# The last batch's cross-attention softmax in two halves of heads, gates in three parts, finer waits

## The edit

In step 15, batch 31's softmax is cut in two halves of 8 heads. DVE does maximum and subtract of the first half, then of the second, and only then x2 of batch 29; ACT takes the exp of the first half ahead of batch 30's three pT copies and that of the second behind them; DVE sums and inverts both halves and then divides the second half itself, while POOL divides the first. In every step POOL's division is three instructions instead of two (main keys of heads 0 to 7, of heads 8 to 15, other keys), each counted by `pn_done`; TensorE waits for each group of transposes by itself, and the weighted sum waits for each group's copy by itself instead of for the last. In the loop's steps `self_values` now comes before the x2 transposes on TensorE. In step 16, router batches 16 to 27 stand behind the last weighted sum instead of ahead of the last transposes, and gates are made in three parts (batches 0 to 15, 16 to 27, 28 to 31), the first of them ahead of the last residual on DVE and behind the last pT copies on ACT.

```diff
+DIVIDED = [(0, 0, HEADS // 2, 0, KEYS_MAIN), (HEADS // 2 * KEYS_MAIN, HEADS // 2, HEADS // 2, 0, KEYS_MAIN),
+           (HEADS * KEYS_MAIN, 0, HEADS, KEYS_MAIN, KEYS)]
+GATE_PARTS = [(0, 16), (16, B - 4), (B - 4, B)]
...
+        def last_divided(eng, half, done):
+            h, n = HEADS // 2 * half, HEADS // 2
+            for at_pn, a, b in ((h * KEYS_MAIN, 0, KEYS_MAIN), (HEADS * KEYS_MAIN + h * KEYS_REST, KEYS_MAIN, KEYS)):
+                eng.tensor_tensor(
+                    pn[:, 1, at_pn:at_pn + n * (b - a)].rearrange("p (h k) -> p h k", h=n),
+                    pc[:, 1, :].rearrange("p (h k) -> p h k", h=HEADS)[:, h:h + n, a:b],
+                    crcp[:, 1, h:h + n].unsqueeze(2).to_broadcast([P, n, b - a]), ALU.mult).then_inc(done, 1)
...
# POOL, step
-                    for at_pn, a, b in ((0, 0, KEYS_MAIN), (HEADS * KEYS_MAIN, KEYS_MAIN, KEYS)):
-                        i = pool.tensor_tensor(
...
-                    i.then_inc(pn_done, 1)
+                    for at_pn, h, n, a, b in DIVIDED:
+                        pool.tensor_tensor(
...
+                            crcp[:, e, h:h + n].unsqueeze(2).to_broadcast([P, n, b - a]), ALU.mult).then_inc(pn_done, 1)
...
-                if cross:
+                if first == PAIRS - 1:
+                    pool.wait_ge(last_rcp, 1)
+                    last_divided(pool, 0, last_pn_pool)
+                    second_power(p, 0)
+                elif cross:
                     divided(1)
                     second_power(p, 0)
...
# ACT, step
+                def last_weights(k):
+                    half = pc[:, 1, HK // 2 * k:HK // 2 * (k + 1)]
+                    act.wait_ge(last_sub, k + 1)
+                    act.activation(half, half, ACT.Exp).then_inc(last_exp, 1)
...
                 if post:
                     cross_pT(1)
+                if first == PAIRS:
+                    gates_exp(0)
...
+                if first == PAIRS - 1:
+                    last_weights(0)
                 if cross:
                     cross_pT(0)
+                if first == PAIRS - 1:
+                    last_weights(1)
...
-                if cross:
+                if cross and first < PAIRS - 1:
                     cross_exp(1)
...
# DVE, step
+                def last_shifted(k):
+                    if k == 0:
+                        wait(dve, s2_full, 2 * p + 2)
+                    s = last_part(k, PS[:, 0:3, :].rearrange("p a b -> p (a b)")[:, 0:HK])
+                    h = slice(HEADS // 2 * k, HEADS // 2 * (k + 1))
+                    link(dve.tensor_reduce(cmax[:, 1, h], s, AX.X, ALU.max))
+                    dve.tensor_tensor(last_part(k, pc[:, 1, :]), s, cmax[:, 1, h].unsqueeze(2).to_broadcast([P, HEADS // 2, KEYS]),
+                                      ALU.subtract).then_inc(last_sub, 1)
+
+                def last_sums(k):
+                    h = slice(HEADS // 2 * k, HEADS // 2 * (k + 1))
+                    dve.wait_ge(last_exp, k + 1)
+                    link(dve.tensor_reduce(csum[:, 1, h], last_part(k, pc[:, 1, :]), AX.X, ALU.add))
+                    dve.reciprocal(crcp[:, 1, h], csum[:, 1, h]).then_inc(last_rcp, 1)
...
                 if first == PAIRS:
-                    gates_shifted(0, B - 4)
+                    gates_shifted(0)
+                    gates_divided(0)
                 if post:
                     second_stats(p - 1, 1, 1 - parity)
...
-                if cross:
+                if first == PAIRS - 1:
+                    last_shifted(0)
+                    last_shifted(1)
+                elif cross:
                     cross_max(1)
                 if post:
                     second_norm(p - 1, 1, 1 - parity, nth - 1)
                 if first == PAIRS:
-                    gates_divided(0, B - 4)
-                if cross:
+                    gates_shifted(1)
+                    gates_divided(1)
+                if cross and first < PAIRS - 1:
                     cross_sub(1)
...
-                if cross:
+                if first == PAIRS - 1:
+                    last_sums(0)
+                    last_sums(1)
+                    dve.wait_ge(last_rcp, 2)
+                    last_divided(dve, 1, last_pn_dve)
+                elif cross:
                     cross_sum(1)
...
# TensorE, step
                 def cross_pT(q, e):
-                    wait(pe, pn_done, 2 * q + e + 1)
                     for g, (a, b) in enumerate(GROUPS):
                         name = ("P2T", e, g)
                         bank = unit(name)
+                        if first == PAIRS:
+                            if g != 1:
+                                pe.wait_ge(last_pn_pool, 1 + g // 2)
+                            if g:
+                                pe.wait_ge(last_pn_dve, g)
+                        else:
+                            wait(pe, pn_done, 3 * (2 * q + e) + g + 1)
...
-                    ring_wait_copied(pe, at, ("P2T", e, 2))
-                    if e == 0:
-                        wait(pe, rest_in[parity], 32 * (nth + 1 - parity))
                     for c in range(CH):
+                        if c % 4 == 0:
+                            ring_wait_copied(pe, at, ("P2T", e, c // 4))
+                        if c == 8 and e == 0:
+                            wait(pe, rest_in[parity], 32 * (nth + 1 - parity))
...
                 if post:
-                    if first == PAIRS:
-                        router(ROUTER_BATCHES[1], B - 4)
                     cross_pT(p - 1, 1)
...
                 if post:
                     cross_out(1, 1 - parity)
+                if first == PAIRS:
+                    pe.wait_ge(g_sub, 1)
+                    router(ROUTER_BATCHES[1], B - 4)
...
+                if prep and cross:
+                    self_values()
                 if post:
                     wait(pe, x2_done, 2 * (p - 1) + 2)
...
-                if prep and cross:
-                    self_values()
```

More of the change, by code:

```diff
@@ L386, in decoder_layer @@
         pn_done = sem("pn_done")
+        last_sub = sem("last_sub")
+        last_exp = sem("last_exp")
+        last_rcp = sem("last_rcp")
+        last_pn_pool = sem("last_pn_pool")
+        last_pn_dve = sem("last_pn_dve")
         smin_done = sem("smin_done")
@@ L647, in _ @@
                 sp.wait_ge(stored[k], 16 * PAIRS // 2)
-            sp.wait_ge(gates_done, 2)
+            sp.wait_ge(gates_done, 3)
             by_token = table.rearrange("(t b) d -> t b d", t=P)
@@ L739, in divided @@
                     wait(pool, crcp_done, 2 * p + e + 1)
[L740 to L745 removed]
+                    for at_pn, h, n, a, b in DIVIDED:
+                        pool.tensor_tensor(
+                            pn[:, e, at_pn:at_pn + n * (b - a)].rearrange("p (h k) -> p h k", h=n),
+                            pc[:, e, :].rearrange("p (h k) -> p h k", h=HEADS)[:, h:h + n, a:b],
+                            crcp[:, e, h:h + n].unsqueeze(2).to_broadcast([P, n, b - a]), ALU.mult).then_inc(pn_done, 1)
                 def second_power(q, e):
@@ L840, in set_up_units, with gates_exp @@
                         setup_copy(k, set_up)
+            def gates_exp(k):
+                a, z = GATE_PARTS[k]
+                act.wait_ge(g_sub, k + 1)
+                act.activation(gates[:, a:z, :], gates[:, a:z, :], ACT.Exp).then_inc(g_exp, 1)
             def copy(at, name, dst, src):
@@ L987, in step @@
                 if first == PAIRS:
-                    act.wait_ge(g_sub, 1)
-                    act.activation(gates[:, 0:B - 4, :], gates[:, 0:B - 4, :], ACT.Exp).then_inc(g_exp, 1)
+                    gates_exp(1)
             act.wait_ge(small_in, 16 * 2)
@@ L993, in _ @@
             attention_steps(act, step)
-            act.wait_ge(g_sub, 2)
-            act.activation(gates[:, B - 4:B, :], gates[:, B - 4:B, :], ACT.Exp).then_inc(g_exp, 1)
+            gates_exp(2)
             def copy_rows(e, h):
@@ L1085, in link, with gates_shifted @@
                 dve.wait_ge(chain, links[0])
-            def gates_shifted(a, z):
-                dve.wait_ge(logits_full, 1 if a == 0 else 2)
+            def gates_shifted(k):
+                a, z = GATE_PARTS[k]
+                dve.wait_ge(logits_full, k + 1)
                 logits = small[:, 0:B * E].rearrange("p (b e) -> p b e", e=E)
@@ L1093, in gates_shifted, with gates_divided @@
                                   ALU.subtract).then_inc(g_sub, 1)
-            def gates_divided(a, z):
-                dve.wait_ge(g_exp, 1 if a == 0 else 2)
+            def gates_divided(k):
+                a, z = GATE_PARTS[k]
+                dve.wait_ge(g_exp, k + 1)
                 link(dve.tensor_reduce(gsum[:, a:z], gates[:, a:z, :], AX.X, ALU.add))
@@ L1130, in cross_sum, with last_part @@
                     dve.reciprocal(crcp[:, e, :], csum[:, e, :]).then_inc(crcp_done, 1)
+                def last_part(k, t):
+                    return t.rearrange("p (h k) -> p h k", h=HEADS)[:, HEADS // 2 * k:HEADS // 2 * (k + 1), :]
```

(12 more changed lines are left out.)

## The computation

```python
scores = jnp.einsum('bhqk,bhsk->bhqs', q, k) * scale      # cross-attention
attn = jax.nn.softmax(scores, axis=-1)                    # over the 77 keys, per head
heads = jnp.einsum('bhqs,bhsv->bhqv', attn, v)
...
scores = jax.nn.softmax(xt @ Wr, axis=-1)                 # gates, 8 per token
G, idx = jax.lax.top_k(scores.T, k)                       # k = 1024 tokens for each expert
X_in = xt[idx]
h = jax.nn.gelu(jnp.einsum('ekd,edh->ekh', X_in, W1) + b1[:, None, :], approximate=False)
X_e = jnp.einsum('ekh,ehd->ekd', h, W2) + b2[:, None, :]
contrib = (G[..., None] * X_e).reshape(E * k, D)
```

## Baseline

| | |
|---|---|
| median of 3 runs | 601.22 us (598.22, 601.22, 603.19) |
| profiled execution, its own time | 600.97 us |
| its span in the trace | 598.9 us |
| TensorE busy over the span | 90% |
| DVE, ACT, POOL busy | 69%, 55%, 44% |
| attention ends, by the gate transposes | 371.45 us from the start |

### Its profile

One profiled execution on the slowest core, in us unless ns is written; L12 is line 12 of the kernel. 1 busy time (PEld: TensorE's weight loads), 2 busy tenths in 40 slices (PEclk: granted clock), 3 DMA queues, 4 the chain that ended last, 5 costly groups with the idle time before them and its releaser, 6 DMA issues.

```text
span 598.9 us, 11015 instructions
## 1 busy us (share of the span) xinstructions
PE 537.2 (90%) x3469; PEld 426.0 (71%) x3469; DVE 416.1 (69%) x996; ACT 331.2 (55%) x680; POOL 263.6 (44%) x328
## 2 busy tenths in 40 slices
PE   7899999999999999999999896998999999999300
PEld 6768888898888888788988684566677477667200
DVE  3685776787687677667876874788768764558683
ACT  3567676777767776777767532442432534443033
POOL 2123523434252444325242421002777777778673
PEclk9999999999999999999999998998999999999755
DMA  6034342233234113422321403900223352665552
GB/s 208 30 68 117 108 122 63 81 106 104 50 98 132 50 55 112 122 56 93 102 75 46 147 10 129 297 13 11 57 56 106 131 162 83 189 195 184 186 191 88
DMA packets 62149, 63.41 MB, mean 106 GB/s; under 512 B 11809, under 2 KB 48930, under 8 KB 61858
## 3 DMA queue, kind: packets, MB, share of 16 engines
q1 hardware_dynamic: 58096, 55.37, 30.2%
q0 software_dynamic: 3584, 7.58, 4.5%
q10 hardware_dynamic: 434, 0.02, 0.0%
HBM read 36.85 MB, written 26.08 MB: 105 GB/s over the span
## 4 chain that ended last, share of the span: by engine, by line
PE 76%; DVE 10%; ACT 5%; issue 3%; DMA 2%; POOL 2%; SPq 0%; POOLq 0%; ACTq 0%; DVEq 0%
PE PS L1519 17%; PE PS L1571 10%; PE PS L1549 9%; PE PS L1833 8%; PE PS L1855 7%; PE PS L1559 6%; PE PS L1746 4%; PE PS L1756 4%; PE PS L1612 2%; DVE pc L1332 2%; ACT shared L867 2%; DMA wheadsT<-in_W_K 1%; PE PS L1590 1%; PE PS L1603 1%; PE PS L1619 1%
## 5 line engine op out<-in xcount | busy, mean ns | idle before, releaser
L741 POOL TENSOR_TENSOR pn<-pc,crcp 128x1024 f32<-128x1024 f32 x64 | 78.5, 1247 | 144.1 <-DVE crcp L1130 144.1
L1006 ACT ACTIVATE shared<-PS,b1T 128x512 f32<-128x512 f32 x88 | 60.5, 687 | 86.0 <-PE PS L1746 49.8
L776 POOL DMA_INDIRECT shared<-table,idx x56 | 55.5, 991 | 64.6 <-DVE idx L1339 48.2
L1549 PE MATMUL PS<-shared,x1T 128*128 128x512 f32 (+1 forms) x192 | 72.5, 513 | 1.3 <-ACT x1T L882 1.0
L786 POOL DMA_INDIRECT spread<-pn,idx x56 | 61.3, 1094 | 17.1 <-issue 16.2
L1116 DVE TENSOR_REDUCE cmax<-PS 128x16 f32<-128x1232 f32 x32 | 46.1, 1441 | 27.2 <-PE PS L1549 26.6
L844 ACT ACTIVATE shared<-PS 128x308 f32<-128x308 f32 x120 | 47.6, 434 | 30.1 <-PE PS L1519 30.0
L1127 DVE TENSOR_REDUCE csum<-pc 128x16 f32<-128x1232 f32 x32 | 45.8, 1432 | 23.0 <-ACT pc L856 23.0
L1549 PEld LDWEIGHTS PS<-shared,x1T 128*128 128x128 f32 x192 | 34.9, 189 | 37.7 <-issue 35.3
L1833 PE MATMUL PS<-pT,w 128*128 128x512 f32 x112 | 53.6, 611 | 3.3 <-ACT pT L1001 3.3
L844 ACT ACTIVATE pT<-PS 128x512 f32<-128x512 f32 (+2 forms) x97 | 44.1, 526 | 20.6 <-PE PS L1559 20.5
(11 more groups left out here) (191 smaller groups left out, 1196.8 us busy)
## 6 DMA issues: line engine op xcount, KB each, us to landing
spread<-zeros SPq DMA_DIRECT2D x112, 128.0 KB, 1.8
shared<-spread SPq DMA_DIRECT2D x56, 256.0 KB, 4.1
xboth<-in_x SPq DMA_DIRECT2D x16, 256.0 KB, 2.6
w<-in_W SPq DMA_DIRECT2D x2, 1792.0 KB, 9.2
rest<-stage SPq DMA_DIRECT2D x56, 52.0 KB
table<-x SPq DMA_DIRECT2D x16, 128.0 KB, 1.9
fin<-table SPq DMA_DIRECT2D x1, 2048.0 KB, 19.7
out_x<-fin SPq DMA_DIRECT2D x8, 256.0 KB, 2.0
```

What stands on the lines that cost most here:

```text
L741: i = pool.tensor_tensor(pn[:, e, at_pn:at_pn + HEADS * (b - a)].rearrange("p (h k) -> p h k", h=HEADS), pc[:, e, :].rearrange("p (h k) -> ...
L776: pool.indirect_dma_start(xg[:, e % 3, h, :], None, table, bass.IndirectOffsetOnAxis(ap=idx[:, e, h:h + 1], axis=0)).then_inc(gathered[e % ...
L1006: act.activation(hid[:, c, 512 * h:512 * h + 512], PS[:, HID_BANKS[k % len(HID_BANKS)], :], ACT.Gelu, bias=b1T[:, bias:bias + 1]).then_inc ...
L1549: i = pe.matmul(PS[:, n, 0:b - a], x1T[:, e, :], A[:, 2 * A_SLOT[phase] + e, a:b], start=True, stop=True)
```

## A guess before measuring

The loop was taken as a gapless TensorE stream, the seam behind it as a chain of waits; 600.97 - 3.4 (chain) - 1.0 (clock) = 596.6, so 596.8 for the median, range 594.5 to 598.5, chance 0.60.

## On the chip

Change in run time: -0.76%.

Over 20 executions the changed kernel takes 598.38 us in the median (595.47 to 606.28), the kernel before, over 20, 602.45 (598.22 to 606.85), so 4.07 less; the ratio is 0.9924 [0.9898, 0.9949]. The same changed kernel timed again beside the experiments gave 0.9952 [0.9910, 0.9995]. The ratios leave out executions more than 1.5% above the fastest of the same kernel, which are 2 of these 20, 4 of the 12 of the repetition and none of the kernel before; the medians of all executions stand at 0.9932 and 0.9997. By the ratios 3 to 5 us are won, under one per cent; the shortest executions lie 2.75 us apart (595.47 against 598.22), in the repetition 2.67 (596.62 against 599.29).

What follows compares the result with a forecast made beforehand.

Steps and rivals of the forecast that it cites:

- The chain: Seam between attention and expert part: gate transposes at 368.09 instead of 371.45, -3.4 us, bounds 2.6 to 4.0.
- rival (a): Behind the seam the clock falls as before, so only the seam's 3.4 is won: 597.8 us; chance 0.17.
- (1): Weighted sum at 346.67 starts after the first of three pT copies, at 345.89: gain 0.78 us.
- (4): Last weighted sum, again by finer waits, starts at 359.83 instead of 363.12: gain 3.3 us.
- (2): Last batch's softmax halves: subtractions end at 352.82 and 354.36; TensorE waits about 1.1 for x2, giving back 0.3 to 0.4.
- (3): Last batch's division: pn whole at 357.6 instead of 360.87; transposes move from 360.93 to 358.43, so 2.5 us count.
- Rival (b): DVE, carrying halves, x2, sums and division in the seam, runs late and eats the gain: 599.5 us; chance 0.13.
- (5): Router batches 16 to 27 behind the last sum cover x2 but for about 0.2: x2 transposes at 364.6, gain 3.1.
- (6): Gates in three parts: DVE's last maximum 1.1 behind the last router's start instead of 1.35; gate transposes at 368.09.
- The loop: Attention loop: added waits and POOL's three-piece division change nothing, 0 taken; ends 1.2 us lost or about 0.9 gained.
- rival (c): In the loop each added wait exposes a weight load: 96 x 0.19 = 18 us slower, 615 us; chance 0.03.
- The clock: Around gate transposes and first threshold rounds: low clock costs 2.0 us; avoided (-2.0) or again (0), middle -1.0 taken.

Runs made afterwards that it cites:

- the first profile: Profile of the changed kernel, an execution of 605.76 us, in its first timing against the kernel before: 598.38 us median, ratio 0.9924.
- the second profile: Profile of the same changed kernel, nothing altered, timed again beside the experiments: span 595.1 us, ratio 0.9952 to the kernel before.

## Looking back

### Why the prediction was right, point by point

**The sum.** Forecast 596.8 against 601.22, -4.4; measured -4.1 by the medians (602.45 to 598.38), -4.6 by the ratio (0.0076 x 602) and -2.9 by that of the repetition. The chain of forecast -3.4 measures -2.88 where the clock holds, within its bounds of 2.6 and 4.0; the two kernels with filled waits, 596.47 and 598.93, put the change at -2.5, and the shortest executions at -2.7. So the order of the chain is what was right. That the medians agree with -4.4 to 0.3 is in part luck: 1.0 of it was for the clock, and no profile of the change shows more than 0.3 of that (below). The time alone could not tell: rival (a)'s 597.8 lies in the forecast's range too, and 598.38 is nearer to it than to 596.8.

**(1) and (4), the finer waits, are the mis-sized term.** Forecast: 0.78 by the first of three copies, so the last sum 3.3 earlier. Measured: first sum 4.19 behind the first scores instead of 4.63, and last sum 18.13 instead of 21.08, so 2.95. I read the copies and not the ring: the sum's bank is that of the second copied group. The first sum's shortfall cost nothing, because x2 sets the time behind it; the last one's is on the chain, 0.34 of the 0.5 by which the chain fell short. The prediction's own sign, no wait longer than 0.2 before either sum, did not come.

**(2) and (3), halves and division.** The subtractions end 10.66 and 12.20 behind the first scores (351.48 + 0.80 and 353.02 + 0.80), forecast 10.78 and 12.32. The division is whole at 357.14, TensorE comes at 357.97: 16.35 behind the first scores, forecast 16.39. The x2 wait came, 0.47 us where 1.1 was forecast: x2 was ready 12.45 behind the first scores (353.73 + 0.34), forecast 12.60, but TensorE came out of the router at 10.75 instead of 10.26, in the main because the first sum had gained 0.44 and not 0.78. Rival (b), DVE late, needed the loss of a lead that is still 0.83.

**(5) Router behind the sum.** It covers x2 whole: no bracket before the last x2 transposes, and the router sets their time. Forecast gain 3.1, measured 2.61; what is missing is 0.34 from (4), and the rest is the router and the sum, together a little longer than 0.105 an instruction made them. That this order pays only with the halves, and they only with it, was in the steps (the router stands where TensorE waited), but not said as a condition; the runs show it: +0.2, a loss, and -2.4 together.

**(6) Gates in three parts.** 1.77 becomes 1.52, -0.25 as forecast (1.35 to 1.1). That holds at the full clock: where the last router stands at a low one and takes 1.87, the gate transposes come 3.39 behind its start with the change and 3.40 with the finer waits alone.

**The loop.** 0 forecast, +0.13 measured; rival (c) is refuted by the 196 more waits. Prices: POOL's thirds of 512 columns take 1064 ns in the mean, forecast 1.07 us; DVE's halves 790 to 800, forecast 0.80. DVE's own division, forecast 0.69 and 0.26, took 909 and 255 in the first profile and 692 and 430 in the second.

**The clock.** Forecast -1.0 as a middle between 0 and -2.0; the profiles show the end of 0, the mechanism of rival (a). TensorE's idle time ahead of the gate transposes shrank as forecast, from 4.4 to 2.0 us (0.47 and 1.52), and the clock fell all the same, from about 367.3 in the second profile. The first evaluation still comes 4.15 behind the gate transposes, and the first round of thresholds takes 2.80 (372.30 to 375.10), not 2.03:

```profile
372.30 0.17 DVE L1351 TENSOR_SCALAR_CACHE_REDUCE passed<-PS 128x7 f32<-128x7 f32 x1 [1.43 <-PE PS L1863]
...
375.10 0.17 DVE L1351 TENSOR_SCALAR_CACHE_REDUCE passed<-PS 128x7 f32<-128x7 f32 x1 [0.98 <-PE PS L1863]
```

The first profile has 4.14 and 2.37 there, before has 4.15 and 2.67, so the term measures +0.1 and -0.3. Its price of 2.0 was right: the kernel before with its waits filled has 2.04 less there. What the prediction did not have is a fall earlier in the seam, which cost the first profile over 4 us. The Trainium skill, "TensorE: Matmul & The Clock Gate", section "The HAM clock gate", has the moment of the clock's change not tied to the kernel's start and different from run to run; it says so of the rise at a kernel's start. The two profiles agree for a fall late in a kernel: the clock first falls 12.1 us behind the first scores in one and 25.6 in the other, and the same instructions take 30.97 and 26.53 us.

The rest of the kernel is 0.5 and 1.3 shorter in the two profiles, which was not traced to an instruction. It is not clear that the change has a part in it: the halves alone, which win no time, have 226.49 us there, and before's 227.45 is the longest of all the profiles. Between -2.5 and -4.6 the runs leave open how much is the clock's.

### What to carry to other kernels

In this chain of waits a part paid only when the work that stood in its wait moved too: list for each wait both what is late and what fills it, and cost the edits together. Before pricing a finer wait, follow the buffer ring as well as the data: the bank's earlier reader can be the later of the two. And where a clock level differs between two executions of one kernel, compare stretches at the same level, from the same two instructions.

### What the hardware showed that was not expected

The clock fell in TensorE's first 30 us in some executions of the changed kernel and not in others: 34.09 against 28.93 us to the same instruction, with the same 163 matmuls. It is not the change's doing: the halves alone have 33.88 there and the router order alone 33.84. Ten small matmuls at the start came with a clock of 1.00 there in each of the four profiles that had them.

POOL and DVE, dividing side by side from SBUF, hinder each other, at different instructions in different executions. The divisions by shape, in the changed kernel and then in the same kernel timed again:

```profile
L481 DVE TENSOR_TENSOR pn<-pc,crcp 128x512 f32<-128x512 f32 x1 | 0.9, 909 | 0.0
L481 POOL TENSOR_TENSOR pn<-pc,crcp 128x104 f32<-128x104 f32 x1 | 0.4, 366 | 0.0
L481 DVE TENSOR_TENSOR pn<-pc,crcp 128x104 f32<-128x104 f32 x1 | 0.3, 255 | 0.0
```

```profile
L481 DVE TENSOR_TENSOR pn<-pc,crcp 128x512 f32<-128x512 f32 x1 | 0.7, 692 | 0.0
L481 POOL TENSOR_TENSOR pn<-pc,crcp 128x104 f32<-128x104 f32 x1 | 0.9, 914 | 0.0
L481 DVE TENSOR_TENSOR pn<-pc,crcp 128x104 f32<-128x104 f32 x1 | 0.4, 430 | 0.0
```

In the first, DVE's 512 columns take 0.22 us longer than in the second; in the second, the 104 columns take 0.55 longer on POOL and 0.18 on DVE. The halves without the other parts had neither (691, 367 and 254 ns). In the second profile the whole is still 0.8 ahead of TensorE. The Trainium skill, "SBUF — State Buffer", section "SBUF: two separate sides", has the pair of ports that both engines use as an exclusive lock for the whole of an instruction, when DVE has two inputs in SBUF and GpSimd reads SBUF too; the one that comes second waits. A loss now on one side and now on the other agrees with that, and no run here separates it from other causes.
